# The last feed-forward stage of a fused two-layer block: hidden units taken in pairs of blocks

## The chip, the cores and the metric

One Trainium2 chip, eight cores, each running the same program on two of the sixteen batch entries. The metric is the device time in microseconds (us) of the slowest core.

## The reference

Each batch entry is a matrix x of 128 rows (tokens here) by 256 columns. Two layers are applied: a convolution-like mixing and a mixture of 16 routed and 2 shared experts, then a 16-head attention, then a feed-forward net. The change touches only that last net:

```
w1 = ternary_weight(W_fc, 64)                 # 1024 x 256, bf16 values
h  = square(relu(layernorm(x) @ w1.T))        # 128 x 1024 per entry
hn = h * rsqrt(mean(h*h, axis=-1) + eps)      # so a mean of FOURTH powers of relu
x  = x + hn @ ternary_weight(W_proj, 64).T    # 1024 -> 256
```

The factor rsqrt(...) belongs to a token, so it can be applied after the second product.

## The kernel before

Every engine's program is written out by hand, in order, with semaphores. TensorE (PE), VectorE (DVE), ScalarE (ACT) and GpSimd (POOL) each take their instructions strictly in that order; the sync engine (SP) starts DMAs. Nothing but the two stores of the result is moved by DMA in the last stage.

The 1024 hidden units are HB = 8 blocks of 128. Tokens of both entries are taken together, so one block is a tile of 128 units by T = 256 tokens. A full-precision operand is split in two parts, high (rounded to fp32r) and low (the rest), and each product is made with both. For each block e:

- PE `first4` (L1376): four products of 256 columns (x_high, then x_low, over KB = 2 halves of the inner dimension) into the PSUM bank `FC_BANK[e % 5]`.
- ACT `relu` (L739): bank to `hid[e % 2]`.
- DVE `hidden_square` (L1047): `y[e % 3] = hid * hid`.
- ACT copy (L749): `hs_high[e % 4]`, the high part of y. `hs_high` and `hs_low` are the experts' tiles `w_high` and `w_low`, which is the name that the profile gives them.
- DVE `hidden_rest` (L1053): `hs_low[e % 4] = y - hs_high`.
- ACT square (L752): `gl[e % 2]`, the fourth power.
- POOL (L563 for the first, L566 after that): `acc += gl`. Seven of the eight blocks go into `acc`.
- PE `second4` (L1385): four products of 256 columns (two entries, high and low) into bank 2.

The order on PE is five `first4`, then `second4(e)` and `first4(e + 5)` in turn, up to `second4(6)`. Then PE waits for `acc` and for the last fourth power and sums over the units with a column of ones (L1400: `acc` and the eighth block's `gl`, for two entries; a full fp32 product is two records in the profile), and then comes `second4(7)`. ACT takes the root of the means (L754), DVE the reciprocal (L1061), and, when `second4(7)` is done too, DVE scales and adds to x (L1065, twice), and SP stores (L445).

ACT's order is relu(0), then for each e: relu(e + 1), copy(e), square(e). DVE's is square(0), then for each e: square(e + 1), rest(e). Rings are guarded: relu(e) waits for DVE's square(e - 2); DVE's square(e) waits for ACT's and DVE's reads of `y` three blocks back; ACT's fourth power waits for POOL two blocks back; and the copies wait for `second4` four blocks back.

Ahead of the stage stand the last layernorm (L337, transposed by L1149 and split by L727 and L1000) and `keep_warm`, bf16 products whose result nobody reads (L1073, L1074).

Of the kernel before, what the change touches and what calls it, by code (L numbers as in the profile page):

```python
# [15 lines left out]
F32 = mybir.dt.float32  # L16
# [5 lines left out]
ALU = mybir.AluOpType  # L22
ACT = mybir.ActivationFunctionType
# [3 lines left out]
P = 128  # L27
B = 2
L = 256
KB = L // P  # L30
BL = B * L
T = B * P
# [10 lines left out]
HB = HID // P  # L43
# [27 lines left out]
WR, WS = 7, 4  # L71
# [53 lines left out]
FC_BANK = (0, 1, 3, 6, 5)  # L125
NF = len(FC_BANK)

# [16 lines left out]
def build_in(nc, a, out, top):  # L144
# [6 lines left out]
    bank = top.enter_context(nc.psum_tensor("bank", [P, 8, 512], F32))  # L151
# [103 lines left out]
    hs_high = w_high[:, :, 0:T]  # L255
    hs_low = w_low[:, :, 0:T]
# [122 lines left out]
    with nc.Block() as block:  # L379
# [69 lines left out]
        def _(pool):  # L449
# [110 lines left out]
            for e in range(HB - 1):  # L560
                pool.wait_ge(h2_ok, e + 1)
                if e == 0:
                    nc.gpsimd.tensor_copy(acc[:, :], gl[:, 0, :]).then_inc(acc_ok, 1)  # L563
                else:
                    pool.wait_ge(acc_ok, e)
                    nc.gpsimd.tensor_tensor(acc[:, :], acc[:, :], gl[:, e % 2, :], ALU.add).then_inc(acc_ok, 1)  # L566

        @block.scalar
        def _(act):
# [165 lines left out]
            def relu(e):  # L735
                act.wait_ge(fc_ok, e + 1)
                if e >= 2:
                    act.wait_ge(h_ok, e - 1)
                nc.scalar.activation(hid[:, e % 2, :], bank[:, FC_BANK[e % NF], 0:T], ACT.Relu).then_inc(relu_ok, 1)  # L739

            relu(0)
            for e in range(HB):
                if e + 1 < HB:
                    relu(e + 1)

                act.wait_ge(h_ok, e + 1)
                if e >= WS:
                    act.wait_ge(used4, e - WS + 1)
                nc.scalar.copy(hs_high[:, e % WS, :], y[:, e % 3, :]).then_inc(h_high, 1)  # L749
                if e >= 2:  # L750
                    act.wait_ge(acc_ok, e - 1)
                nc.scalar.activation(gl[:, e % 2, :], y[:, e % 3, :], ACT.Square).then_inc(h2_ok, 1)  # L752
# [4 lines left out]
        def _(dve):  # L757
# [284 lines left out]
            def hidden_square(e):  # L1042
                dve.wait_ge(relu_ok, e + 1)
                if e >= 3:
                    dve.wait_ge(h2_ok, e - 2)
                    dve.wait_ge(h_low, e - 2)
                nc.vector.tensor_tensor(y[:, e % 3, :], hid[:, e % 2, :], hid[:, e % 2, :], ALU.mult).then_inc(h_ok, 1)  # L1047

            def hidden_rest(e):
                dve.wait_ge(h_high, e + 1)  # L1050
                if e >= WS:
                    dve.wait_ge(used4, e - WS + 1)
                nc.vector.tensor_tensor(hs_low[:, e % WS, :], y[:, e % 3, :], hs_high[:, e % WS, :].bitcast(F32), ALU.subtract).then_inc(h_low, 1)  # L1053

            hidden_square(0)
            for e in range(HB):
                if e + 1 < HB:
                    hidden_square(e + 1)
                hidden_rest(e)
# [3 lines left out]
            dve.wait_ge(used4, HB)  # L1063
# [5 lines left out]
        def _(pe):  # L1069
# [296 lines left out]
            def first4(e):  # L1366
                if e == 0:
                    pe.wait_ge(x4_high, 2)
                    pe.wait_ge(t_kept, 4)
                if e >= NF:  # L1370
                    pe.wait_ge(relu_ok, e - NF + 1)
                for n, xs in enumerate((x_high, x_low)):
                    if e == 0 and n == 1:
                        pe.wait_ge(x4_low, 2)
                    for k in range(KB):
                        mm = nc.tensor.matmul(bank[:, FC_BANK[e % NF], 0:T], fc[:, k, P * e:P * e + P], xs[:, k, :],  # L1376
                                              start=(k == 0 and n == 0), stop=(k == KB - 1 and n == 1))
                mm.then_inc(fc_ok, 1)

            def second4(e):  # L1380
                pe.wait_ge(h_high, e + 1)
                pe.wait_ge(h_low, e + 1)
                for b in range(B):
                    for n, hs in enumerate((hs_high, hs_low)):
                        mm = nc.tensor.matmul(bank[:, 2, L * b:L * b + L], hs[:, e % WS, P * b:P * b + P], proj[:, e, :],  # L1385
                                              start=(e == 0 and b == 0 and n == 0), stop=(e == HB - 1 and n == 1), skip_group_check=True)
                mm.then_inc(used4, 1)

            for e in range(NF):
                first4(e)  # L1390
            for e in range(HB - 1):
                second4(e)
                if e + NF < HB:
                    first4(e + NF)

            pe.wait_ge(acc_ok, HB - 1)
            pe.wait_ge(h2_ok, HB)
            for b in range(B):
                for n, sq in enumerate((acc, gl[:, (HB - 1) % 2, :])):
                    mm = nc.tensor.matmul(bank[:, 4, b:b + 1], sq[:, P * b:P * b + P], one[:, :], start=(b == 0 and n == 0), stop=(n == 1),  # L1400
                                          skip_group_check=True)
            mm.then_inc(summed, 1)
            second4(HB - 1)
# [74 lines left out]
```

## Time and profile before

| what | value |
|---|---|
| median of 3 runs | 166.75 us (166.63 to 167.5) |
| profiled execution, slowest core (core 1), first to last instruction | 164.5 us |
| the eight cores' spans | 160.8 to 164.5 us |
| PE / DVE / ACT / POOL busy | 82% / 66% / 59% / 43% of the span |
| the last stage, from the first product of L1376 to the last instruction | 148.5 to 164.5 us |

The span is 2.25 us shorter than the median of the runs, which also hold what lies around the first and last instruction. Of TensorE the profile also lists the granted clock (PEclk): 1.00 is 2.4 GHz, 0.50 is 1.2 GHz, and a value between is a stretch that has both.

### The profile page before, as it was taken

How to read it: one execution, taken by the hardware profiler on the slowest of the kernel's cores; microseconds unless marked ns; L12 is line 12 of the kernel's file. 1: busy time of each engine (PE TensorE's matmuls, PEld its weight loads, DVE VectorE, ACT ScalarE, POOL GpSimd, SP SyncE). 2: the span in 40 equal slices, each digit the busy share in tenths (PEclk: the TensorE clock that was granted, in tenths of full speed). 3: DMA queues.
4: the chain of work that ended last, by engine and by line, in shares of the span. 5: the costliest groups of instructions: out<-in, count | busy, mean ns of one | idle time of the engine just before them, and what ended most of it. 6: DMA issues, size and time to landing. Idle time of an engine off the chain costs nothing.

```text
span 164.5 us, 3755 instructions; the slowest of 8 cores (160.8 to 164.5 us)
## 1 busy us (share of the span) xinstructions
PE 135.5 (82%) x1026; PEld 97.6 (59%) x1026; DVE 109.4 (66%) x227; ACT 96.3 (59%) x186; POOL 70.8 (43%) x119
## 2 busy tenths in 40 slices
PE   6459999715999999999987449999799998699861
PEld 4356667303999898999865326454343433678651
DVE  3570736362445555899999674888777887865972
ACT  4712457823596299957310405446988799866840
POOL 3009770891027557999801960132324310100730
PEclk9987999975599999999999975999999999999999
DMA  4798795792106546656121000000000000000001
GB/s 96 168 356 272 133 266 214 251 306 108 48 12 195 140 142 154 160 178 193 52 74 56 16 0 0 0 0 4 0 4 2 2 0 4 2 4 0 0 2 64
DMA packets 6777, 15.12 MB, mean 92 GB/s; under 512 B 1398, under 2 KB 3205, under 8 KB 6405
## 3 DMA queue, kind: packets, MB, share of 16 engines
q1 hardware_dynamic: 6341, 14.61, 29.7%
q10 hardware_dynamic: 416, 0.27, 0.7%
q8 instruction: 9, 0.15, 0.4%
q14 instruction: 11, 0.09, 0.2%
HBM read 14.21 MB, written 0.67 MB: 90 GB/s over the span
## 4 chain that ended last, share of the span: by engine, by line
PE 41%; issue 15%; ACT 13%; DVE 13%; SPq 8%; DMA 7%; DVEq 1%; ACTq 0%
PE bank L1179 9%; DMA w_raw<-in_experts 7%; PE bank L1285 6%; PE bank L1217 5%; PE bank L1270 5%; PE bank L1310 4%; PE bank L1332 3%; SPq L387 3%; DVE x_all L870 2%; ACT work L707 2%; DVE xn L337 2%; PE bank L1295 2%; DVE y L1047 1%; DVE front L935 1%; DVE t_sum L926 1%
## 5 line engine op out<-in xcount | busy, mean ns | idle before, releaser
L498 POOL TENSOR_TENSOR w_low<-w_raw,w_high 128x512 fp32r<-128x512 f32 x18 | 23.3, 1308 | 14.8 <-ACT w_high L574 14.6
L986 DVE TENSOR_REDUCE mx<-bank 128x2 f32<-128x512 f32 x32 | 21.1, 687 | 6.9 <-PE bank L1285 6.5
L1179 PE MATMUL bank<-x_high,w_high 128*128 128x256 f32 x72 | 23.5, 327 | 0.3 <-DVE y L860 0.3
L1179 PE MATMUL bank<-x_low,w_high 128*128 128x256 f32 x72 | 20.9, 290 | 0.0
L1179 PE MATMUL bank<-x_high,w_low 128*128 128x256 f32 x72 | 20.8, 289 | 0.0
L1217 PE MATMUL bank<-w_raw,y 128*128 128x256 f32 x72 | 18.5, 381 | 2.0 <-DVE x_all L870 1.8
L707 ACT ACTIVATE work<-bank 128x512 f32<-128x512 f32 x32 | 17.2, 603 | 2.3 <-PE bank L1310 1.8
L1179 PEld LDWEIGHTS bank<-x_high,w_high 128*128 128x128 f32 x72 | 14.4, 200 | 1.8 <-issue 1.4
L1217 PEld LDWEIGHTS bank<-w_raw,y 128*128 128x128 f32 x72 | 12.3, 188 | 3.9 <-issue 2.9
L633 ACT ACTIVATE gl<-bank,bcol 128x256 f32<-128x256 f32 x18 | 8.5, 475 | 10.4 <-PE bank L1179 10.1
L1179 PEld LDWEIGHTS bank<-x_low,w_high 128*128 128x128 f32 x72 | 14.4, 200 | 0.3
L1179 PEld LDWEIGHTS bank<-x_high,w_low 128*128 128x128 f32 x72 | 14.4, 200 | 0.0
L1073 PE MATMUL bank<-warm 128*128 128x256 bf16 x49 | 12.2, 292 | 1.6 <-DVE warm L758 1.6
L1310 PE MATMUL bank<-qs,kz 128*128 128x256 bf16 x64 | 11.9, 273 | 1.4 <-ACT work L707 1.2
L574 ACT CAST w_high<-w_raw 128x512 fp32r<-128x512 f32 x18 | 11.0, 617 | 3.5 <-DMA w_raw<-in_experts 3.5
L860 DVE SCALAR_TENSOR_TENSOR y<-bank,bcol,gl 128x256 f32<-128x256 f32 x18 | 8.6, 480 | 6.5 <-PE bank L1179 5.3
L1285 PE MATMUL bank<-kz,qs 128*128 128x512 bf16 x32 | 12.2, 396 | 0.0
L1074 PE MATMUL bank<-warm 128*128 128x256 bf16 x49 | 12.1, 290 | 0.0
L547 POOL TENSOR_SCALAR mpt<-mx 128x8 bf16<-128x8 f32 x8 | 2.3, 286 | 21.6 <-DVE mx L986 21.6
L870 DVE SCALAR_TENSOR_TENSOR x_all<-bank,cw,x_all 128x256 f32<-128x256 f32 x22 | 9.9, 477 | 2.5 <-PE bank L1217 2.5
L793 DVE TENSOR_TENSOR work<-bank,work 128x512 f32<-128x512 f32 x8 | 5.3, 689 | 8.2 <-ACT work L594 5.1
L541 POOL TENSOR_TENSOR front<-front,t_scale 128x1024 bf16<-128x1024 bf16 x4 | 7.5, 1907 | 7.7 <-DVE front L935 7.7
(194 smaller groups left out, 314.0 us busy)
## 6 DMA issues: line engine op xcount, KB each, us to landing
w_raw<-in_experts SPq DMA_DIRECT2D x18, 384.0 KB, 3.6
front<-in_toeplitz SPq DMA_DIRECT2D x4, 512.0 KB, 9.8
front<-in_w_fc SPq DMA_DIRECT2D x1, 1024.0 KB, 7.0
front<-in_w_proj SPq DMA_DIRECT2D x1, 1024.0 KB, 9.9
pick_q<-in_pick_q SPq DMA_DIRECT2D x1, 576.0 KB, 10.9
att_k_dram<-kpart SPq DMA_DIRECT2D x3, 128.0 KB, 3.1
kz<-att_k_dram SPq DMA_DIRECT2D x2, 192.0 KB
x_all<-in_x ACTq DMA_DIRECT2D x1, 256.0 KB, 5.4
```

Source lines behind the costliest of these rows:

```text
L498: nc.gpsimd.tensor_tensor(w_low[:, s, :], w_raw[:, j % WR, 0:WU], w_high[:, s, :].bitcast(F32), ALU.subtract).then_inc(w_low_ok, 1)
L574: nc.scalar.copy(w_high[:, j % WS, :], w_raw[:, j % WR, 0:WU]).then_inc(w_high_ok, 1)
L707: nc.scalar.activation(probs[:, g % (2 * RING), :], bank[:, 3 + g % 3, :], ACT.Exp).then_inc(probed, 1)
L860: nc.vector.scalar_tensor_tensor(out=y[:, j % 3, :], in0=bank[:, 2 + j % 2, 0:T], scalar=bcol[:, 1, expert(j):expert(j) + 1], in1=gl[:, j ...
L870: nc.vector.scalar_tensor_tensor(out=x_all[:, b, :], in0=bank[:, out_bank(j), L * b:L * b + L], scalar=cw[:, b, CT + expert(j):CT + expert ...
L986: nc.vector.tensor_reduce(mx[:, u, i % KB, :, i // KB], bank[:, g % 3, :].rearrange("p (e s) -> p e s", e=2), AX_X, ALU.max).then_inc(redu ...
L1073: nc.tensor.matmul(bank[:, at, 0:2 * P], warm[:, 0:P], warm[:, :], start=True, stop=True)
L1074: nc.tensor.matmul(bank[:, at, 2 * P:4 * P], warm[:, 0:P], warm[:, :], start=True, stop=True)
L1179: mm = nc.tensor.matmul(o, w[:, j % WS, c], xs[:, k, :], start=(k == 0 and n == 0), stop=(k == KB - 1 and n == 2))
L1217: mm = nc.tensor.matmul(o, y[:, j % 3, P * b:P * b + P], w_raw[:, j % WR, WU:WE], start=(j != 1 and (b == 0 or j in HELPED)), stop=(j >= S ...
L1285: nc.tensor.matmul(bank[:, g % 3, :], qs[:, n, L * b + P * k:L * b + P * k + P], kz[:, :, UNIT_PAIR[n], L * b:L * b + L], start=True, stop ...
L1310: mm = nc.tensor.matmul(bank[:, 3 + g % 3, L * k:L * k + L], kz[:, e, UNIT_PAIR[n], L * b + P * k:L * b + P * k + P], qs[:, n, L * b:L * b ...
```

## The change

The eight blocks become HP = 4 pairs. One PSUM bank holds a pair (two times 256 columns), and every operation of ACT, DVE and POOL on it is one of 512 columns. Each pair has its own place for relu (`h_relu`), its square (`h_sq`, both in the attention's `work`), its high and low parts (the four slots of `w_high`, `w_low`) and its fourth power (`h_4`, in `front`). So all waits that guarded a ring go. PE makes the four `first4` at once and then `second4(0)` to `second4(2)`; a `first4` or `second4` is now eight products. POOL adds pair 1 and pair 2 to pair 0 over 512 columns, and then the two halves of that over 256: three sums where there were one copy and six sums. The last pair is not added on POOL: the products with the column of ones take three operands (`acc` and both halves of pair 3) where there were two.

```
--- before.py
+++ after.py
@@ -122,8 +122,8 @@
 NEGATED_FIRST = 4
 
 TURN_BANK = (0, 1, 3, 4)
-FC_BANK = (0, 1, 3, 6, 5)
-NF = len(FC_BANK)
+FC_BANK = (0, 1, 3, 6)
+HP = HB // 2
 
 
 def out_bank(j):
@@ -252,8 +252,10 @@
     fc = sb("fc", [P, KB, HID], F32R)
     proj = sb("proj", [P, HB, L], F32R)
     acc = sb("acc", [P, T])
-    hs_high = w_high[:, :, 0:T]
-    hs_low = w_low[:, :, 0:T]
+    hs_high, hs_low = w_high, w_low
+    h_sq = work[:, 0:HB, :].rearrange("p (n e) t -> p n (e t)", e=2)
+    h_relu = work[:, HB:2 * HB, :].rearrange("p (n e) t -> p n (e t)", e=2)
+    h_4 = front[:, 3 * NW:3 * NW + HP * 2 * T].rearrange("p (n c) -> p n c", n=HP)
     rms = sb("rms", [P, 2, B])
 
 
@@ -557,13 +559,13 @@
                 pool.wait_ge(folded, FOLDED * b + 2 * (FOLD_PIECES if b else 1))
                 nc.gpsimd.tensor_tensor(val[:, b, :], val[:, b, :], mask_all[:, L * b:L * b + L], ALU.mult).then_inc(val_masked, 1)
 
-            for e in range(HB - 1):
-                pool.wait_ge(h2_ok, e + 1)
-                if e == 0:
-                    nc.gpsimd.tensor_copy(acc[:, :], gl[:, 0, :]).then_inc(acc_ok, 1)
-                else:
-                    pool.wait_ge(acc_ok, e)
-                    nc.gpsimd.tensor_tensor(acc[:, :], acc[:, :], gl[:, e % 2, :], ALU.add).then_inc(acc_ok, 1)
+            for n in range(1, HP - 1):
+                pool.wait_ge(h2_ok, n + 1)
+                if n > 1:
+                    pool.wait_ge(acc_ok, n - 1)
+                nc.gpsimd.tensor_tensor(h_4[:, 0, :], h_4[:, 0, :], h_4[:, n, :], ALU.add).then_inc(acc_ok, 1)
+            pool.wait_ge(acc_ok, HP - 2)
+            nc.gpsimd.tensor_tensor(acc[:, :], h_4[:, 0, 0:T], h_4[:, 0, T:2 * T], ALU.add).then_inc(acc_ok, 1)
 
         @block.scalar
         def _(act):
@@ -732,24 +734,18 @@
             norm_root(act, 3, 1)
             split_high(1)
 
-            def relu(e):
-                act.wait_ge(fc_ok, e + 1)
-                if e >= 2:
-                    act.wait_ge(h_ok, e - 1)
-                nc.scalar.activation(hid[:, e % 2, :], bank[:, FC_BANK[e % NF], 0:T], ACT.Relu).then_inc(relu_ok, 1)
+            def relu(n):
+                act.wait_ge(fc_ok, n + 1)
+                nc.scalar.activation(h_relu[:, n, :], bank[:, FC_BANK[n], :], ACT.Relu).then_inc(relu_ok, 1)
 
             relu(0)
-            for e in range(HB):
-                if e + 1 < HB:
-                    relu(e + 1)
-
-                act.wait_ge(h_ok, e + 1)
-                if e >= WS:
-                    act.wait_ge(used4, e - WS + 1)
-                nc.scalar.copy(hs_high[:, e % WS, :], y[:, e % 3, :]).then_inc(h_high, 1)
-                if e >= 2:
-                    act.wait_ge(acc_ok, e - 1)
-                nc.scalar.activation(gl[:, e % 2, :], y[:, e % 3, :], ACT.Square).then_inc(h2_ok, 1)
+            for n in range(HP):
+                if n + 1 < HP:
+                    relu(n + 1)
+
+                act.wait_ge(h_ok, n + 1)
+                nc.scalar.copy(hs_high[:, n, :], h_sq[:, n, :]).then_inc(h_high, 1)
+                nc.scalar.activation(h_4[:, n, :], h_sq[:, n, :], ACT.Square).then_inc(h2_ok, 1)
             act.wait_ge(summed, 1)
             nc.scalar.activation(rms[:, 0, :], bank[:, 4, 0:B], ACT.Sqrt, scale=1.0 / HID, bias=epsf[:, :]).then_inc(rms_ok, 1)
 
@@ -1039,28 +1035,23 @@
             norm_apply(dve, 3, 1)
             split_low(1)
 
-            def hidden_square(e):
-                dve.wait_ge(relu_ok, e + 1)
-                if e >= 3:
-                    dve.wait_ge(h2_ok, e - 2)
-                    dve.wait_ge(h_low, e - 2)
-                nc.vector.tensor_tensor(y[:, e % 3, :], hid[:, e % 2, :], hid[:, e % 2, :], ALU.mult).then_inc(h_ok, 1)
-
-            def hidden_rest(e):
-                dve.wait_ge(h_high, e + 1)
-                if e >= WS:
-                    dve.wait_ge(used4, e - WS + 1)
-                nc.vector.tensor_tensor(hs_low[:, e % WS, :], y[:, e % 3, :], hs_high[:, e % WS, :].bitcast(F32), ALU.subtract).then_inc(h_low, 1)
+            def hidden_square(n):
+                dve.wait_ge(relu_ok, n + 1)
+                nc.vector.tensor_tensor(h_sq[:, n, :], h_relu[:, n, :], h_relu[:, n, :], ALU.mult).then_inc(h_ok, 1)
+
+            def hidden_rest(n):
+                dve.wait_ge(h_high, n + 1)
+                nc.vector.tensor_tensor(hs_low[:, n, :], h_sq[:, n, :], hs_high[:, n, :].bitcast(F32), ALU.subtract).then_inc(h_low, 1)
 
             hidden_square(0)
-            for e in range(HB):
-                if e + 1 < HB:
-                    hidden_square(e + 1)
-                hidden_rest(e)
+            for n in range(HP):
+                if n + 1 < HP:
+                    hidden_square(n + 1)
+                hidden_rest(n)
             dve.wait_ge(rms_ok, 1)
             nc.vector.reciprocal(rms[:, 1, :], rms[:, 0, :]).then_inc(inv_ok, 1)
             dve.wait_ge(inv_ok, 1)
-            dve.wait_ge(used4, HB)
+            dve.wait_ge(used4, HP)
             for b in range(B):
                 nc.vector.scalar_tensor_tensor(out=x_all[:, b, :], in0=bank[:, 2, L * b:L * b + L], scalar=rms[:, 1, b:b + 1],
                                                in1=x_all[:, b, :], op0=ALU.mult, op1=ALU.add).then_inc(outed, 1)
@@ -1363,44 +1354,45 @@
             turn(3, 1, xt4_turned, 7)
             keep_warm(5, 6)
 
-            def first4(e):
-                if e == 0:
+            def first4(n):
+                if n == 0:
                     pe.wait_ge(x4_high, 2)
                     pe.wait_ge(t_kept, 4)
-                if e >= NF:
-                    pe.wait_ge(relu_ok, e - NF + 1)
-                for n, xs in enumerate((x_high, x_low)):
-                    if e == 0 and n == 1:
+                for part, xs in enumerate((x_high, x_low)):
+                    if n == 0 and part:
                         pe.wait_ge(x4_low, 2)
-                    for k in range(KB):
-                        mm = nc.tensor.matmul(bank[:, FC_BANK[e % NF], 0:T], fc[:, k, P * e:P * e + P], xs[:, k, :],
-                                              start=(k == 0 and n == 0), stop=(k == KB - 1 and n == 1))
+                    for side in range(2):
+                        e = 2 * n + side
+                        for k in range(KB):
+                            mm = nc.tensor.matmul(bank[:, FC_BANK[n], T * side:T * side + T], fc[:, k, P * e:P * e + P], xs[:, k, :],
+                                                  start=(part == 0 and side == 0 and k == 0), stop=(k == KB - 1 and part == 1), skip_group_check=True)
                 mm.then_inc(fc_ok, 1)
 
-            def second4(e):
-                pe.wait_ge(h_high, e + 1)
-                pe.wait_ge(h_low, e + 1)
-                for b in range(B):
-                    for n, hs in enumerate((hs_high, hs_low)):
-                        mm = nc.tensor.matmul(bank[:, 2, L * b:L * b + L], hs[:, e % WS, P * b:P * b + P], proj[:, e, :],
-                                              start=(e == 0 and b == 0 and n == 0), stop=(e == HB - 1 and n == 1), skip_group_check=True)
+            def second4(n):
+                pe.wait_ge(h_high, n + 1)
+                pe.wait_ge(h_low, n + 1)
+                for side in range(2):
+                    for b in range(B):
+                        at = T * side + P * b
+                        for part, hs in enumerate((hs_high, hs_low)):
+                            mm = nc.tensor.matmul(bank[:, 2, L * b:L * b + L], hs[:, n, at:at + P], proj[:, 2 * n + side, :],
+                                                  start=(n == 0 and side == 0 and b == 0 and part == 0),
+                                                  stop=(n == HP - 1 and side == 1 and part == 1), skip_group_check=True)
                 mm.then_inc(used4, 1)
 
-            for e in range(NF):
-                first4(e)
-            for e in range(HB - 1):
-                second4(e)
-                if e + NF < HB:
-                    first4(e + NF)
-
-            pe.wait_ge(acc_ok, HB - 1)
-            pe.wait_ge(h2_ok, HB)
-            for b in range(B):
-                for n, sq in enumerate((acc, gl[:, (HB - 1) % 2, :])):
-                    mm = nc.tensor.matmul(bank[:, 4, b:b + 1], sq[:, P * b:P * b + P], one[:, :], start=(b == 0 and n == 0), stop=(n == 1),
+            for n in range(HP):
+                first4(n)
+            for n in range(HP - 1):
+                second4(n)
+
+            pe.wait_ge(acc_ok, HP - 1)
+            pe.wait_ge(h2_ok, HP)
+            for b in range(B):
+                for part, sq in enumerate((acc, h_4[:, HP - 1, 0:T], h_4[:, HP - 1, T:2 * T])):
+                    mm = nc.tensor.matmul(bank[:, 4, b:b + 1], sq[:, P * b:P * b + P], one[:, :], start=(b == 0 and part == 0), stop=(part == 2),
                                           skip_group_check=True)
             mm.then_inc(summed, 1)
-            second4(HB - 1)
+            second4(HP - 1)
 
 
 def lay_out(inputs):
```

## Rows read from the trace of the kernel before

**Rows 1.** The page: its head.
```profile
span 164.5 us, 3755 instructions; the slowest of 8 cores (160.8 to 164.5 us)
```

**Rows 2.** Chain that ended last, end of core 1: start us, us, what.
```profile
158.08 0.89 DVE w_low L1053
...
159.10 0.71 PE bank L1385 x4
159.82 0.80 PE bank L1400 x8
...
161.40 0.48 DVE x_all L1065
```

**Rows 3.** Timeline of core 1, three engines in mid-stage: start us, us, what.
```profile
154.02 0.41 DVE L1047 TENSOR_TENSOR y<-hid 128x256 f32<-128x256 f32 x1
154.24 0.80 POOL L566 TENSOR_TENSOR acc<-acc,gl 128x256 f32<-128x256 f32 x1 [0.42 <-ACT gl L752]
154.36 0.96 DVE L1053 TENSOR_TENSOR w_low<-y,w_high 128x256 fp32r<-128x256 f32 x1
154.58 0.41 ACT L749 CAST w_high<-y 128x256 fp32r<-128x256 f32 x1 [0.27 <-DVE y L1047]
154.89 0.41 ACT L752 ACTIVATE gl<-y 128x256 f32<-128x256 f32 x1
155.21 0.36 ACT L739 ACTIVATE hid<-bank 128x256 f32<-128x256 f32 x1
...
155.51 0.74 POOL L566 TENSOR_TENSOR acc<-acc,gl 128x256 f32<-128x256 f32 x1 [0.47 <-ACT gl L752]
155.58 0.95 DVE L1053 TENSOR_TENSOR w_low<-y,w_high 128x256 fp32r<-128x256 f32 x1
```

**Rows 4.** One line, L1053 on core 1: durations in ns, least, median, most.
```profile
L1053 DVE TENSOR_TENSOR w_low<-y,w_high x8: 411/952/958, 150.9 to 158.9; 128x256 fp32r<-128x256 f32 x8
```

**Rows 5.** Groups by shape, 512 columns: busy us, mean ns of one.
```profile
L574 ACT CAST w_high<-w_raw 128x512 fp32r<-128x512 f32 x18 | 11.0, 617 | 3.5 <-DMA w_raw<-in_experts 3.5
L594 ACT COPY work<-bank 128x512 f32<-128x512 f32 x8 | 4.1, 601 | 7.8 <-PE bank L1110 7.8
L810 DVE TENSOR_TENSOR x_all<-x_all,rest 128x512 f32<-128x512 f32 x1 | 0.7, 683 | 0.0
L528 POOL TENSOR_TENSOR rest<-qkf,kpart 128x512 f32<-128x512 f32 x1 | 1.2, 1169 | 0.0
L505 POOL TENSOR_TENSOR qkf<-qkf,mask_all 128x512 f32<-128x512 f32 x1 | 1.3, 1326 | 0.0
```

**Rows 6.** Timeline of core 1: four copies of 512 columns back to back.
```profile
19.84 2.05 ACT L594 COPY work<-bank 128x512 f32<-128x512 f32 x4 [2.20 <-PE bank L1110]
```

**Rows 7.** Timeline of core 1, PE and ACT at the start of the stage.
```profile
149.13 0.40 PE L1376 MATMUL bank<-x_high,fc 128*128 128x256 f32 x2
149.36 0.40 PE L1376 MATMUL bank<-x_low,fc 128*128 128x256 f32 x2
149.39 0.86 ACT L739 ACTIVATE hid<-bank 128x256 f32<-128x256 f32 x2 [1.24 <-PE bank L1376]
```

**Rows 8.** Timeline of core 0, PE from the end of the expert stage.
```profile
82.67 1.10 PE L1217 MATMUL bank<-w_raw,y 128*128 128x256 f32 x4 [0.62 <-DVE x_all L870]
84.99 2.05 PE L1217 MATMUL bank<-w_raw,y 128*128 128x256 f32 x4 [1.22 <-DVE x_all L870]
```

**Rows 9.** Core 0 in stretches: us, PE busy (x), PEclk, DMA share, GB/s.
```profile
81.50:85.00 3.50, 1.66 (x8) 1.00 0.16 66
85.00:88.25 3.25, 3.25 (x11) 0.50 0.14 55
...
153.20:156.60 3.40, 2.40 (x19) 1.00 0.01 2
156.75:158.00 1.25, 0.82 (x4) 0.50 0.00 0
```

**Rows 10.** Core 5 at the end of its stage, columns as in the group above.
```profile
158.00:159.00 1.00, 1.00 (x6) 0.62 0.00 0
```

## The prediction

> **What bounds the kernel now.** I read the page's head first: the slowest core spans 164.5 us [rows 1]; the median of the runs is 166.75, so 2.25 us lie around the span and I let the change move both alike. Then the chain that ended last, to see which engine sets the end of the stage: through the stage it goes round in ACT relu, DVE square, ACT copy, and its last links are DVE's low part (L1053), four products of `second4(6)`, eight records of the sums with ones, and the final DVE operation at 161.40 [rows 2]. Then the timeline of mid-stage for the period itself: POOL's sums start at 154.24 and 155.51, DVE's low parts at 154.36 and 155.58, so one block takes 1.22 us [rows 3]. ACT's copy, square and relu step by 0.31 and 0.32, and the relu takes 0.36 (154.58 to 155.57): about 1.0 of 1.22, so ACT is not full. What stretches the period is DVE's low part. It takes 411 ns at best and 952 in the median [rows 4]. The timeline says why: POOL's sum runs 155.51 to 156.25, DVE's subtraction starts at 155.58 and ends at 156.53, 0.28 after POOL let go [rows 3]. A DVE operation with two SBUF inputs stands still while a POOL sum runs, and then streams its 256 columns.
>
> **Costs of the new operations.** Over 512 columns ACT takes 0.60 from a bank and 0.617 from SBUF, DVE 0.683 [rows 5]. Back to back, four ACT copies take 2.05, so a step is (2.05 - 0.60)/3 = 0.49 [rows 6]; for the SBUF ones I take 0.51. DVE overlaps its neighbour by about 0.07 (154.02 + 0.41 against 154.36 [rows 3]), so its step is 0.61. POOL's 512-column sum is not in the trace; its two-input operations over 512 take 1.17 (one input bf16) and 1.33 (both fp32) [rows 5]. I take 1.28. Over 256 it is 0.74. A product steps by 0.117 ((149.36 - 149.13)/2 [rows 7]). Handovers: 0.1 between ACT and DVE, 0.2 from ACT's fourth power to POOL (155.30 to 155.51 [rows 3]), 0.14 from DVE to PE (158.97 to 159.10 [rows 2]).
>
> **What it removes.** Half of ACT's and DVE's instructions: a pair costs ACT 0.49 + 0.51 + 0.51 = 1.51 and DVE 1.22, against 2.43 for two blocks now. The ring waits never ended an idle time here, so removing them is worth nothing by itself; the seven POOL operations become three. PE's products stay 64 in number.
>
> **What it adds.** Four more products stand before the first relu: 4 x 0.117 = 0.47. The sums with ones get three operands, 12 records for 8; at 0.80/8 [rows 2] that is 0.40 on the path. The tail behind the last sum is `second4(3)`, eight products, not four: 0.47.
>
> **The walk**, in the times of core 1's trace. The first relu is at 149.39 now [rows 7], with the four products more at 149.86, and ends at 150.46; then square to 151.24 and copy from 151.34. From there ACT is full: fourth power of pair 0 ends at 152.47, of pair 1 at 153.98, of pair 2 at 155.49; relus end at 151.40, 152.97, 154.48. `second4(0)` starts at 152.95 and `second4(1)` at 154.52, each 8 x 0.117 = 0.94 long.
>
> POOL's first sum starts at 154.18 and ends near 155.5. DVE's square of pair 3 is due at 154.58: it stands behind it and ends at 155.5 + 0.28 + 0.27 = 156.06 (0.79 late). POOL's second sum is due at 155.69 and waits for that square's stream. Behind the square DVE has the low part of pair 2 queued. Who goes first? At 154.24 POOL came while DVE was in a square with the next subtraction ready behind it, and POOL won: the subtraction took 0.96 [rows 3]. So the second sum runs 155.98 to 157.18, the low part of pair 2 ends at 157.73, and `second4(2)` starts at 157.88. The third sum, 0.15 after the second, waits for that stream and ends at about 158.35; the low part of pair 3 ends at 158.9. PE: `second4(2)` to 158.89, twelve records to 160.12, `second4(3)` to 161.3, final DVE operation at 161.40. Now it is at 161.40. So at this clock the whole gain of about 0.9 us that the walk has without the standing still (fourth powers and copies by ACT's step alone give 160.5) is eaten: the sum is 0.0, with +0.2 if DVE goes first instead. POOL's 1.17 to 1.33 moves it by -0.2 to +0.1.
>
> The Trainium skill's page "SBUF — State Buffer", section "Who interferes with whom", says that a VectorE operation with two SBUF inputs and a GpSimd operation that reads SBUF exclude each other, and that the order of issue decides. By it POOL goes first at 155.98, as in the 154.24 row, and the sum is 0.0; by DVE first it is +0.2.
>
> **The clock.** In this walk PE does 0.94 us of products at 152.95, 0.94 at 154.52, and then nothing from about 155.6 to 157.9: 2.3 us idle, where a group of four now takes 0.71 [rows 2] of every 1.22 and leaves gaps of 0.5. Does TensorE's granted clock stand that? Core 0 did two groups of four at the end of the experts, with 0.62 and 1.22 idle ahead of them; after the second the clock was at 0.50 (1.2 GHz), and four products took 2.05 instead of 1.10 [rows 8]. In those 3.5 us PE was busy for 1.66 [rows 9]. The new stage is thinner than that. And the last stage is at its edge already: on core 0 the clock was 1.00 to 156.60 and 0.50 from 156.75 [rows 9], on core 5 it fell between 158 and 159 [rows 10], both near the end of PE's work, about where the near-empty sums are. On core 1 it did not fall. I expect the fall in the new gap, on most cores.
>
> Price: with the clock at 0.50 from `second4(2)` on, 16 products step by about 0.215 (the row of 2.05 to 1.10 is a factor 1.9) instead of 0.117: 16 x 0.098 = 1.6. The twelve records of one column have no row at 1.2 GHz: between nothing and double, 0 to 1.2; they are bound by loading 128 columns of weights, nearest to the products, so I take 1.0. The last product's latency grows by 0.1. Sum 2.7; bounds 1.6 to 3.0. If the clock falls only within the sums, it is 0.9 to 2.
>
> The Trainium skill's page "TensorE: Matmul & The Clock Gate", section "Why this matters for your kernels", warns of long idle gaps between bursts of matmuls, longer than the one here. By that rule the clock would stay and the time be 166.75; rows 8 show it fall with less, and I weigh them more.
>
> **The rivals.**
> (1) Forecast: POOL and DVE hold each other up, PE goes idle, the clock falls: 166.75 + 0.0 + 2.65, so 169.4. Its own range 167.8 to 170.2. Chance 0.68, with the cases of a later or partial fall.
> (2) The clock stays. 166.75 + 0 to 0.2, so 166.8: all ACT saves goes into the standing still, the longer sums and the longer last group. For it: core 1 kept 1.00 to the end of its stage. Against: rows 8 and 9. Chance 0.20.
> (3) Faster. The mechanism is POOL's first sum: if DVE's square of pair 3 gets through ahead of it (it needs to be issued by 154.2, 0.4 earlier than I have it, or the sum to come 0.4 later), `second4(2)` starts at 156.0, PE's gap is 0.5 and the clock stays. Then the last sum ends at 157.9, the twelve records at 159.2 and the final operation comes at 160.5: -0.9, 165.9. For it: ACT's path is 0.9 per pair shorter, and each block's subtraction now pays 0.54. Against: the sums over 512 columns hold DVE for longer at a time, and ACT is full, so relu 3 cannot be early. Chance 0.12.
>
> **Numbers.** Under 0.5% (0.83 us) a measurement of this kernel can hardly tell from none. Case 3 is the faster one, 0.12; case 2 is same, 0.20; case 1 slower, 0.68. The range goes from case 2's lower edge, 166.5, to 170.0.
>
> **What would show it.** Right: POOL has three sums of about 1.3, 1.3 and 0.7; DVE's square of pair 3 and the low parts of pairs 2 and 3 take over 1 us where 0.68 is their own; PE idles about 2 us ahead of the third `second4`; the granted clock shows 0.50 in that group or the sums, and products step by 0.21. Wrong: three DVE operations of 0.68 there, or a PEclk of 1.00 until the end. I would also be wrong if ACT's operations in SBUF step by much other than 0.51, as the walk hangs on it until 155.5.

## The result and the profile after

The changed kernel takes 170.06 us in the median of 4 runs (168.75 to 170.5), the one before 166.84 beside it. The ratio is 1.0175, 95% interval 1.0127 to 1.0224: slower, by 2.1 to 3.7 us. The forecast was 169.4; the median lies 0.06 above the upper end of the range, 170.0 (the ratio applied to the 166.75 from which the forecast started gives 169.7). In some executions of any of these kernels the cores of one die run at a lower clock throughout and the time is longer; such executions are left out of all ratios.

The slowest core's span went from 164.5 to 168.8 [rows 1]. That is 4.3 us, and 1.43 of them lie ahead of the stage and are no effect of the change: the slowest core reached it at 148.53 before and at 149.96 after, and the eight cores of one execution reach it at very different times (144.2 to 150.0 after). I therefore measure the stage by itself, from the first product of `first4` to the start of the final DVE operation. Before, it takes 12.87 us on core 1 (148.53 to 161.40), 12.87 or 12.88 on five cores, and 13.05 to 13.10 on cores 0, 3 and 5, where the granted clock fell in the last `second4`. After, it takes 15.74 us (149.96 to 165.70 on core 0), and 15.73 or 15.74 on seven cores: +2.87 us. The eighth, core 5, has 13.99 and is told of below. Between cores on which the clock takes the same course, stages repeat within 0.03 us, so the experiments are read by them.

The chain of the changed kernel that ended last (core 0; start us, us, what) answers to [rows 2]:

```profile
156.00 0.47 DVE work L1040
156.46 0.92 issue
157.38 1.76 DVE w_low L1044
159.14 0.14 issue
159.28 2.04 PE bank L1378 x8
161.32 2.35 PE bank L1392 x12
163.67 1.93 PE bank L1378 x8
...
165.70 0.48 DVE x_all L1056
```

Its two halves are two different losses. First DVE: the square of pair 3 (L1040) and the low parts (L1044). Here are DVE and POOL in the same stretch, answering to [rows 3]:

```profile
155.08 0.68 DVE L1044 TENSOR_TENSOR w_low<-work,w_high 128x512 fp32r<-128x512 f32 x1
156.00 1.46 DVE L1040 TENSOR_TENSOR work<-work 128x512 f32<-128x512 f32 x1 [0.23 <-ACT work L739]
157.38 2.88 DVE L1044 TENSOR_TENSOR w_low<-work,w_high 128x512 fp32r<-128x512 f32 x2
```
```profile
155.55 1.36 POOL L566 TENSOR_TENSOR front<-front 128x512 f32<-128x512 f32 x1 [10.96 <-ACT front L748]
157.14 1.45 POOL L566 TENSOR_TENSOR front<-front 128x512 f32<-128x512 f32 x1 [0.23 <-ACT front L748]
158.73 0.99 POOL L568 TENSOR_TENSOR acc<-front 128x256 f32<-128x256 f32 x1
```

POOL's first sum ends at 156.91; DVE's square, started at 156.00, ends at 157.46, 0.55 later. The second sum ends at 158.59, and the low part behind it at 159.14, again 0.55 later. In the kernel before it was 0.28 over 256 columns [rows 3], half as much for half the columns. Durations on the other seven cores are the same within 0.02 us. Where no sum is under way the same instruction takes 0.68 (155.08).

Then PE, the group ahead of the gap and the one behind it, answering to [rows 8]:

```profile
156.81 0.28 PE L1378 MATMUL bank<-proj,w_low 128*128 128x256 f32 x1
159.28 0.55 PE L1378 MATMUL bank<-proj,w_high 128*128 128x256 f32 x1 [2.19 <-DVE w_low L1044]
159.63 0.41 PE L1378 MATMUL bank<-proj,w_low 128*128 128x256 f32 x1
159.84 0.41 PE L1378 MATMUL bank<-proj,w_high 128*128 128x256 f32 x1
```

PE waits 2.19 us, and behind the wait a product takes 0.41 instead of 0.28 and steps by 0.21 instead of 0.12. The granted clock of core 0 by stretches (us, busy of PE, PEld, DVE, ACT, POOL, PEclk), answering to [rows 9]:

```profile
155.00:157.10 2.10, 1.69 (x13) 1.31 (x11) 1.86 (x3) 1.94 (x4) 1.36 (x1) 1.00 0.00 0
157.10:159.30 2.20, 0.02 (x1) 0.05 (x1) 2.20 (x3) 1.15 (x2) 2.02 (x2) 0.99 0.00 0
159.30:161.10 1.80, 1.80 (x8) 1.80 (x9) 0.96 (x1) 0.00 (x0) 0.41 (x1) 0.50 0.00 0
161.10:163.50 2.40, 2.40 (x14) 2.40 (x13) 0.00 (x0) 0.00 (x0) 0.00 (x0) 0.50 0.00 0
```

The clock goes from 2.4 to 1.2 GHz at the end of the idle stretch and stays at 1.2 to the end. It does so on seven cores ahead of or right at the third `second4`. Core 5 has the same gap of 2.19 us, but its clock stayed at 1.00 through the third `second4` and fell in the sums with ones, and so it paid for the last group and a part of the sums only:

```profile
155.79 0.28 PE L1378 MATMUL bank<-proj,w_low 128*128 128x256 f32 x1
...
157.39 0.56 PE L1378 MATMUL bank<-proj,w_high 128*128 128x256 f32 x1
157.75 0.41 PE L1378 MATMUL bank<-proj,w_low 128*128 128x256 f32 x1
```

### The profile page after: what moved, and what is told of

Read it like the earlier page. It is cut to its first block, busy times and chain, and to the rows that moved or that the text cites. A ratio compares the mean times of both kernels' runs of the same rounds, so it can differ in the third digit from the quotient of the medians.

```text
span 168.8 us, 3673 instructions; the slowest of 8 cores (163.0 to 168.8 us)
## 1 busy us (share of the span) xinstructions
PE 139.3 (83%) x1030; PEld 101.7 (60%) x1030; DVE 107.7 (64%) x219; ACT 94.7 (56%) x174; POOL 70.2 (42%) x115
## 4 chain that ended last, share of the span: by engine, by line
PE 43%; issue 14%; ACT 13%; DVE 12%; SPq 8%; DMA 8%; DVEq 1%; ACTq 0%
PE bank L1170 9%; DMA w_raw<-in_experts 8%; PE bank L1276 5%; PE bank L1208 5%; PE bank L1261 5%; PE bank L1301 4%; PE bank L1323 3%; SPq L389 3%; DVE x_all L866 2%; PE bank L1378 2%; ACT work L709 2%; SPq L398 2%; DVE xn L339 2%; PE bank L1286 1%; PE bank L1392 1%
## 5 line engine op out<-in xcount | busy, mean ns | idle before, releaser
L1064 PE MATMUL bank<-warm 128*128 128x256 bf16 x49 | 12.8, 301 | 1.6 <-DVE warm L754 1.6
L1301 PE MATMUL bank<-qs,kz 128*128 128x256 bf16 x64 | 11.9, 273 | 1.4 <-ACT work L709 1.2
L1065 PE MATMUL bank<-warm 128*128 128x256 bf16 x49 | 12.7, 300 | 0.0
L1083 PE MATMUL bank<-front 128*128 128x128 f32 x32 | 7.7, 327 | 4.5 <-DMA front<-in_toeplitz 4.4
L1083 PEld LDWEIGHTS bank<-front 128*128 128x128 f32 x32 | 6.8, 224 | 7.7 <-issue 6.8
```

The lines of the kernel that those rows point to most:

```text
L1064: nc.tensor.matmul(bank[:, at, 0:2 * P], warm[:, 0:P], warm[:, :], start=True, stop=True)
L1065: nc.tensor.matmul(bank[:, at, 2 * P:4 * P], warm[:, 0:P], warm[:, :], start=True, stop=True)
L1083: nc.tensor.matmul(bank[:, CONV_BANK[m], at + P:at + L], kv[:, 1, n, :, :].rearrange("p b c -> p (b c)"), tmat[:, n, 0:P], start=True, sto ...
L1301: mm = nc.tensor.matmul(bank[:, 3 + g % 3, L * k:L * k + L], kz[:, e, UNIT_PAIR[n], L * b + P * k:L * b + P * k + P], qs[:, n, L * b:L * b ...
```

## The experiments

Theory A: GpSimd's sums hold VectorE; this eats the gain of the wide operations and opens a gap on TensorE; in the gap the granted clock falls, and that is the loss. Theory B: the wide operations themselves, or a wait that has nothing to do with GpSimd, lengthen the chain, and the clock is a bystander. In what follows "the stage" is the interval above, in us, the same within 0.02 on all cores where one number is given. Ratios are to the kernel before on the same chip.

**1. The gap filled.**

```
             for n in range(HP - 1):
+                if n == 2:
+                    keep_warm(9, 5)
                 second4(n)
```

> The changed kernel with one addition: 18 bf16 products that nobody reads (keep_warm, bank 5, free here) between second4(1) and second4(2), about 18 x 0.109 = 1.96 us in a gap of 2.3 us. GpSimd's sums and all waits stay, so VectorE still stands still behind them. Theory A (the gap costs nothing by itself; what costs is that the granted clock falls in it): the clock stays at 1.00, the products of the third and fourth second4 step by 0.117 instead of 0.213, the sums with ones by 0.10 instead of 0.21, and the stage from its first product to the final VectorE operation goes from 15.7 back to about 12.9 us; time 166.8 to 167.3, about 2.9 below the changed kernel and within 0.3 of the kernel before. Theory B (the wide operations and the standing still lengthen the chain, the clock is a bystander): the time stays at about 170. Theory C (the loss is outside the stage): the stage gets shorter, but the time stays 1 us or more above the kernel before.

Stage 12.89 to 12.92 on all eight cores; ratio 0.997 (0.989 to 1.005), profiled execution 166.28. The chain of core 0:

```profile
156.18 1.77 DVE w_low L1044
157.95 0.14 issue
158.09 1.19 PE bank L1378 x8
159.27 1.23 PE bank L1394 x12
160.50 1.07 PE bank L1378 x8
...
161.67 0.48 DVE x_all L1056
```

DVE's part is the same to 0.01 us (1.77 against 1.76), and the three groups of PE are what shrank: 2.04 to 1.19, 2.35 to 1.23, 1.93 to 1.07. That is 2.83 us, the whole difference of the stages (15.74 to 12.91). The third group starts 9.32 us after the first product in both, so the filling moves nothing but the clock. The loss is the clock, all of it, and B falls in its part on the clock; with the ratio at 0.997 nothing is left for a cause outside the stage (theory C). What remains, 12.91 against 12.87, says that at an unchanged clock the change is worth nothing. Experiments 2 and 4 tell why.

**2. The two wide sums left out.** The mean lacks pairs 1 and 2.

```
-            for n in range(1, HP - 1):
-                ... h_4[:, 0, :] += h_4[:, n, :]
-            pool.wait_ge(acc_ok, HP - 2)
+            pool.wait_ge(h2_ok, 1)
             nc.gpsimd.tensor_tensor(acc[:, :], h_4[:, 0, 0:T], h_4[:, 0, T:2 * T], ALU.add).then_inc(acc_ok, 1)
```

> The changed kernel without GpSimd's two 512-column sums: pairs 1 and 2 are left out of the mean of fourth powers, GpSimd only adds the two halves of pair 0. Theory A: VectorE's square of pair 3 and its last two low parts take 0.69 each instead of 1.4, the third second4 starts 1.8 us earlier, TensorE's gap there shrinks from 2.3 to about 0.5 us, the clock stays for most of the stage; stage about 11.9 us, time about 165.9 (0.9 below the kernel before), with up to 1 more where the clock falls in the tail. Theory B': the wait of VectorE is for something else than GpSimd: the three operations stay long and the time stays near 170.

Stage 11.06, ratio 0.986 (0.976 to 0.996), clock 1.00 to the end on all cores. DVE on core 1:

```profile
154.81 0.69 DVE L1035 TENSOR_TENSOR work<-work 128x512 f32<-128x512 f32 x1
155.41 0.68 DVE L1039 TENSOR_TENSOR w_low<-work,w_high 128x512 fp32r<-128x512 f32 x1
156.35 0.69 DVE L1039 TENSOR_TENSOR w_low<-work,w_high 128x512 fp32r<-128x512 f32 x1 [0.26 <-ACT w_high L742]
```

PE no longer waits for the later sums either (`acc_ok` 1 instead of `HP - 1`, not shown). The three long operations are at their own length, and PE's wait ahead of the third `second4` is 0.18. B falls here too. I was off by 0.8: I had expected 11.9, having taken over from my walk that the sums with ones wait for a late `acc`. With one early sum they don't: they start 8.49 us after the first product (148.78 to 157.27).

**3. The sums on TensorE, in full fp32, behind each pair's `second4`.** Nothing is left out.

```
+            def fourth(n):
+                pe.wait_ge(h2_ok, n + 1)
+                for b in range(B):
+                    for side in range(2):
+                        at = T * side + P * b
+                        mm = nc.tensor.matmul(bank[:, 4, b:b + 1], h_4[:, n, at:at + P], one[:, :], ...)
+                return mm
             for n in range(HP - 1):
                 second4(n)
+                fourth(n)
+            fourth(HP - 1).then_inc(summed, 1)
             second4(HP - 1)
```

> The changed kernel with the sums of fourth powers taken off GpSimd altogether: TensorE multiplies each pair's fourth powers with the column of ones right behind that pair's second4 (8 records a pair, 32 in all instead of 12), nothing is left out. Theory A: no standing still; the walk gives second4(3) its end at 11.5 us after the stage's first product and the final operation at 11.8, against 12.9 before: 165.7 if the clock stays. Against that the 32 records of one column hardly load TensorE: if the clock falls behind second4(2), up to 2 us are lost, 167.7. Theory B: near 170, since the wide operations stay.

Stage 12.06 or 12.07 on seven cores, 12.51 on core 2, where the clock fell in the middle of the last `second4`, behind the sums: its fourth product takes 0.34 us and those after it 0.41. Ratio 0.995 (0.984 to 1.005): the time can't be told from that of the kernel before, the stage is 0.8 shorter. The forecast of 11.8 for the stage was 0.26 short. A group of eight records takes 0.79 us.

**4. The kernel before, without its six sums.** The mean lacks blocks 1 to 6.

```
-            for e in range(HB - 1):
-                ... copy for e == 0, acc += gl after that
+            pool.wait_ge(h2_ok, 1)
+            nc.gpsimd.tensor_copy(acc[:, :], gl[:, 0, :]).then_inc(acc_ok, 1)
```

ACT's and PE's waits for the six sums go with them (not shown).

> The kernel before, without GpSimd's six sums of 256 columns (blocks 1 to 6 are left out of the mean of fourth powers; the first copy stays). It tells what the standing still cost before the change. If VectorE's low part at 0.95 us sets the period of 1.22, the period falls to ScalarE's 0.95 to 1.0 and the time by 5 or 6 x 0.25 = 1.3 us to about 165.5. If the period is set by ScalarE anyway, nothing changes: 166.8.

Stage 10.82, ratio 0.990 (0.982 to 0.999). DVE's low part is 0.42 each time and the period is about 0.9 (squares at 155.16, 156.04, 156.97, 157.85 on core 0):

```profile
155.16 0.42 DVE L1042 TENSOR_TENSOR y<-hid 128x256 f32<-128x256 f32 x1
155.50 0.42 DVE L1048 TENSOR_TENSOR w_low<-y,w_high 128x256 fp32r<-128x256 f32 x1
```

So the sums cost 2.05 us of stage in the kernel before, more than the 1.3 that I expected, since ScalarE keeps up at 0.9 and not 0.95 to 1.0. In the changed kernel the two wide ones cost 1.85 at the same clock (12.91 to 11.06), about as much. With the sums gone from both, blocks (10.82) are ahead of pairs (11.06): that part of theory A falls, as the wide operations by themselves gain nothing in this stage that the standing still could eat.

**5. Pairs, sums on TensorE in fp32r.** ScalarE writes the fourth powers as fp32r, the ones are two columns.

```
-                nc.scalar.activation(h_4[:, n, :], h_sq[:, n, :], ACT.Square).then_inc(h2_ok, 1)
+                nc.scalar.activation(h_4r[:, n, :], h_sq[:, n, :], ACT.Square).then_inc(h2_ok, 1)
-                        mm = nc.tensor.matmul(bank[:, 4, b:b + 1], h_4[:, n, at:at + P], one[:, :], ...)
+                        mm = nc.tensor.matmul(bank[:, 4, 2 * b:2 * b + 2], h_4r[:, n, at:at + P], one_r[:, :], ...)
```

> The changed kernel without any sum on GpSimd: ScalarE writes the fourth powers as fp32r and TensorE multiplies them with two columns of ones right behind each pair's second4, one record a product, 16 in all. Theory A (GpSimd's sums cost by holding VectorE, and by the gap that this opens; their place is free to choose): the stage is 12.07 with the same sums in full fp32 (32 records); with 16 records fewer, those of pairs 2 and 3 in the tail (8 fewer, 0.8 us) for certain, it is 11.1 to 11.3 us and the clock stays; time 1.6 us below the kernel before, about 165.2 where before is 166.8. Theory D (fp32r with so few columns has a cost of its own): 12 us or more.

Stage 10.60 or 10.61, clock 1.00 on all cores; ratio 0.987 (0.979 to 0.995), profiled execution 164.25. Theory D falls. The forecast of 11.1 to 11.3 was too careful: the stage is 1.46 below that of experiment 3, so that nearly all of the 16 records fewer counted. From the second group on the chain is PE at work (core 2):

```profile
154.97 1.19 PE bank L1374 x8
156.16 0.34 PE bank L1387 x4
156.50 0.01 issue
156.50 1.19 PE bank L1374 x8
157.69 0.79 PE bank L1387 x8
158.48 1.07 PE bank L1374 x8
...
159.64 0.48 DVE x_all L1052
```

**6. Blocks, sums on TensorE in fp32r.** The same sums in the kernel before, in the order `second4(e)`, `first4(e + 5)`, `fourth(e)`.

> The kernel before, blocks of 256 columns and its order kept, with the sums taken off GpSimd in the same way (fp32r, two columns of ones, behind each block's second4; 16 records). If pairs of blocks are worth something by themselves (fewer fixed costs on ScalarE and VectorE), this one is slower than the pairs by 0.5 us or more: stage 11.7. If the pairs' longer steps and longer last group eat that, it is as fast or faster: the kernel before without the sums took 10.82 with eight records of full fp32 at the end, so 10.7 to 11.0.

Stage 10.39 to 10.41, ratio 0.988 (0.982 to 0.993), profiled execution 163.82. This and the fifth beat the kernel before by some 2 us; their ratios don't tell them apart, their stages do, by 0.2 in favour of blocks. The chain of core 6 from the first `second4` to the last sums is PE at work; its beginning and end:

```profile
151.66 0.71 PE bank L1379 x4
152.38 0.48 PE bank L1370 x4
152.85 0.12 PE bank L1389 x2
...
157.99 0.35 PE bank L1389 x4
...
159.12 0.48 DVE x_all L1059
```

Where do the pairs lose 0.2? Not at the start. Blocks begin their first `second4` 2.94 us after the first product (148.72 to 151.66), pairs 4.36 (149.03 to 153.39 in experiment 5), but PE works meanwhile: pairs make all 32 products of `first4` ahead of it and blocks 20, and 12 products at 0.117 are 1.40 of the 1.42 us. PE's wait just ahead of it is 0.37 and 0.31. The sums even end a little earlier with pairs, 9.45 us after the first product (149.03 to 158.48) against 9.62 (148.72 to 158.34). The loss is in what stands behind them: the last `second4` of a pair is eight products, and the final operation starts 1.16 after the sums (158.48 to 159.64). With blocks it is four products, the chain goes through ACT's root instead, and the final operation starts 0.78 after the sums (158.34 to 159.12).

**7. The sums later.**

```
                 pool.wait_ge(h2_ok, n + 1)
+                pool.wait_ge(h_low, HP - 1)
```

> The changed kernel with GpSimd's first sum held back until VectorE's low part of pair 2 is done, so the square of pair 3 and the low part of pair 2 run free; only the last low part meets a sum. Theory A: the third second4 starts 1.8 us earlier, with a gap of about 0.5 instead of 2.2 ahead of it. But the sums now end last: first sum to about 1.3 us after that low part, second 1.4 later, third 0.9 later, so the products with ones start about 3.7 us after it and the gap only moves behind the third second4. Stage 13.5 us if the clock stays, 14.5 to 15.5 if it falls in the new gap. Theory B' (the gap ahead of the third second4 has another cause): it stays at 2.2 us.

Stage 15.10 to 15.69, one run, 168.66. PE's wait for the third group is 0.34, and the gap is now behind that group (core 5):

```profile
156.73 0.28 PE L1379 MATMUL bank<-proj,w_low 128*128 128x256 f32 x1
159.88 0.35 PE L1393 MATMUL bank<-one,acc 128*128 128x1 f32 x2 [2.88 <-POOL acc L569]
```

Here the clock stays at 1.00 through the gap of 2.88 us and falls behind it, in the sums with ones, on all eight cores (12.2 to 12.8 us after the first product, the gap ends at 11.5). Four of the eight stages lie above the 15.5 of the forecast. Moving the sums moves the gap.

**8. Copies in place of the wide sums.** The mean lacks pairs 0 and 1.

```
-                nc.gpsimd.tensor_tensor(h_4[:, 0, :], h_4[:, 0, :], h_4[:, n, :], ALU.add)
+                nc.gpsimd.tensor_copy(h_4[:, 0, :], h_4[:, n, :])
```

> The changed kernel with GpSimd's two 512-column sums made into copies of the same width (pairs 0 and 1 are left out of the mean of fourth powers). A copy of 256 columns took 0.40 us on GpSimd where a sum took 0.74, so one of 512 should take about 0.6. Theory A (VectorE stands still as long as a GpSimd instruction that reads SBUF runs, whatever it computes): the square of pair 3 and the low parts are held up by at most 0.3 to 0.5 each instead of 0.8 to 0.9, the gap ahead of the third second4 is about 1 us, the stage about 11.8 to 12.3 if the clock stays. Theory E (only GpSimd instructions with two inputs hold VectorE): the three operations take 0.69 each, and the stage is as with the sums left out, 11.1.

Stage 11.90 to 11.92 on seven cores, 12.06 on core 6; one run, 165.28 against 166.36. DVE and POOL on core 5:

```profile
154.77 0.79 DVE L1040 TENSOR_TENSOR work<-work 128x512 f32<-128x512 f32 x1 [0.23 <-ACT work L739]
155.48 0.68 DVE L1044 TENSOR_TENSOR w_low<-work,w_high 128x512 fp32r<-128x512 f32 x1
156.37 0.81 DVE L1044 TENSOR_TENSOR w_low<-work,w_high 128x512 fp32r<-128x512 f32 x1 [0.21 <-ACT w_high L747]
```
```profile
154.31 0.70 POOL L566 COPY front<-front 128x512 f32<-128x512 f32 x1 [10.94 <-ACT front L748]
155.90 0.74 POOL L566 COPY front<-front 128x512 f32<-128x512 f32 x1 [0.88 <-ACT front L748]
```

The copy ends at 155.01 and the square that met it at 155.56: 0.55 again; for the second copy and the last low part it is 156.64 and 157.18, 0.54. The effect is small, 0.10 and 0.12 us on top of 0.69, but the same on all eight cores within 0.01. A copy holds DVE as a sum does, for as long as it lasts, so theory E (only instructions with two inputs) falls. The stage lies in the forecast by another way than I had thought: PE waits only 0.43 ahead of the third `second4`, where I had about 1, and then 0.53 for `acc`.

**9. A third of the filling.** `keep_warm(3, 5)` in the place of `keep_warm(9, 5)`.

> The changed kernel with 6 unread bf16 products between second4(1) and second4(2) instead of 18, 0.65 us in the gap of 2.3. Theory A says only that the clock decides: on a core where it stays the stage is 12.9, on one where it falls ahead of the third second4 it is 15.7, and between these where it falls later. How many cores keep it is open; I expect about half. Theory B (the clock is a bystander) expects 15.7 on all.

PE's wait behind the six products is 1.52 us. Stage 12.89 or 12.90 on seven cores and 13.97 on core 4, in the profiled execution. I had expected half of the cores to keep the clock. On core 4 it fell in the sums with ones, as on core 5 of the changed kernel: PEclk 0.80 in the first stretch, 0.50 in the second (columns as above).

```profile
155.00:156.00 1.00, 1.00 (x9) 1.00 (x9) 0.00 (x0) 0.00 (x0) 0.00 (x0) 0.80 0.00 0
156.00:158.00 2.00, 2.00 (x9) 1.78 (x9) 0.17 (x1) 0.26 (x1) 0.00 (x0) 0.50 0.00 0
```

## Why the prediction was right, and where a size was off

**The walk.** The third `second4` was due 9.35 us after the first product (148.53 to 157.88); it came at 9.32 (149.96 to 159.28). The gap was forecast as 2.3 and is 2.19. The square of pair 3 was to be 0.79 late and took 1.46 instead of 0.69, 0.77 more. Part of this closeness is luck: POOL's wide sum, which DVE's square follows by 0.55 and which is thus on the path, takes 1.36 and not 1.28, but it starts 5.59 us after the first product instead of 5.65.

**POOL first.** The open point was which goes first when DVE has a second operation queued behind a square and POOL has been waiting. POOL did, on all eight cores. The Trainium skill's page "SBUF — State Buffer" ("Who interferes with whom") has the two exclude each other, and the traces agree: experiment 8 shows it also for a POOL copy, with the square ending 0.55 after the copy did.

**The sum at an unchanged clock.** Forecast 0.0, with +0.2 if DVE went first; experiment 1 has 12.91 against 12.87, +0.04, on cores that keep the clock in both. The reason given for it is only half of the matter. The walk sets a gain of 0.9 against the standing still; but the kernel before stood still as well, and with the sums gone from both (experiments 2 and 4) pairs are 0.24 behind blocks. What the walk has on its other side, the four records more and the last group of eight products, is what remains.

**The clock.** It fell as forecast, on all eight cores, on seven at the third group. This was the choice that carried the forecast, against the Trainium skill's page "TensorE: Matmul & The Clock Gate" ("Why this matters for your kernels"), which warns of idle gaps longer than this one. The measurement decides: on seven of eight cores 2.19 us idle was enough, behind groups of 0.94 us of products with a gap of 0.4 between them, and 6 bf16 products in it kept the clock on seven of eight. It is no sharp rule: core 5 kept its clock through the same gap, all cores of experiment 7 through one of 2.88 us behind three groups, and both lost it in the sums behind. The choice went by one fall in the expert stage [rows 8] and had a chance of 0.68; that seven cores fell as early as the third group, which gives the full price, the rows before could not show.

**Its price: mis-sized, a little.** The term "16 products at 1.6, twelve records at 1.0, latency 0.1", 2.7 in all (2.65 in the forecast), measures 2.83. The products with their latency are 1.71 (2.04 - 1.19 plus 1.93 - 1.07), as forecast. The twelve records are 1.12 (2.35 - 1.23), not 1.0: a record of one column takes 0.196 us at 1.2 GHz against 0.103 at 2.4, and the loading of its 128 columns of weights takes 0.33 against 0.19.

**The rest.** Stage +2.87, median +3.2 us. The 0.35 between them is not traced to a line; it is within the interval (2.1 to 3.7), and what lies ahead of the stage scatters by far more.

**Rival 3** could not be had in the form that I gave it, and was not tried so: holding the sums back (experiment 7) freed the square of pair 3, but gave the gap back behind the third group. Its size, 0.9, was an estimate with all three sums still to be made; without the wide sums the stage is 1.8 below before.

## What to carry to other kernels

Look at what stands between the engines before widening operations: here a GpSimd sum that was "off the path" held VectorE for its whole length and cost 2.05 us of a stage of 12.87, with wide operations as with narrow ones; moving the sums to TensorE won about 2 us with or without pairs. Where a change spaces TensorE's work out, look in the trace for the thinnest stretch that kept the clock and the thickest that lost it, and price the whole tail at half speed if the new stretch lies below; a few unread products in the gap are the cheap test. Work in wider pieces also makes the last piece longer, and nothing covers what stands behind the last sum (1.16 against 0.78 us here).

## What was unexpected of the hardware

Without GpSimd's sums ScalarE's relu, cast and square of a block of 256 columns step by 0.88 us together (0.26, 0.30 and 0.32 on core 6 of experiment 6, relus at 152.09 and 152.97), so there was more room in ScalarE than its busy times had let me assume. A GpSimd copy of 512 columns (0.70 to 0.74 us) holds a two-input VectorE operation as a sum does. And summing with ones in fp32r is not cheaper by the record: with its two records a block steps by 1.17 us (second groups at 152.97, 154.13 and 155.30 in the chain of experiment 6) where its eight products alone take 0.94. It is cheaper because a product is one record and not two: the last four products with ones take 0.35 us in experiment 6 where in the kernel before four take 0.80 [rows 2].
